# Gated linear attention and routed experts on one core: x's statistics and norm moved behind the score levels, two score levels copied by ScalarE, gather before scatter

### What is the reference?

```python
x = x + gla(layernorm(x))      # x: 8 sequences x 512 tokens x 256
#   q = silu(x@wq), k = sigmoid(x@wk), v = x@wv, f = 1-k, sign from cumsum of sign(f-0.5)
#   S = S*f + k v ;  o = (q*scale) S ;  gate, layernorm, @wo        (2 heads of 128)
x = x + ffn(layernorm(x))      # each of 4096 tokens: 1 of 8 experts, the argmax of x@centroids.T
#   alpha*(xs + relu(ln(xs)@w1[e].T + b1[e])@w2[e].T + b2[e]) + (1-alpha)*xs
```

### Which lines change?

- VectorE's `x_stats(nxt)` moves from between levels 2 and 3 to behind `states(b)`; ScalarE's `x_norm(nxt)` from behind the last `mix` to behind the second `gate_sigmoid`; GpSimd's `norm("x", nxt)` from the step's start to behind `double_norm(c)` (and `norm("o", b)`).
- The picks of levels 5 and 6 are no longer predicated copies by VectorE (two instructions each, 128 partitions), but plain copies by ScalarE of the blocks that the mask lets through: four of 32 partitions for level 5, two of 64 for level 6.
- For a tile, GpSimd computes the target rows, then starts the gather of tile n+4, then the scatter of tile n. The last sequence's `scatter_rows` comes after the fourth tile's turn instead of the third's.

```diff
+    MASKED = 5
...
 # GpSimd, step
                 if c is not None and b is not None:
                     need(pool, s_on, TJ, c, 0)
                     norm("o", c)
-                if nxt is not None:
-                    need(pool, s_xn, TJ, nxt, 0)
-                    norm("x", nxt)
                 if c is not None and number(c) > 0:
                     scatter_rows(before(c, 1))
...
                 if a is None:
                     need(pool, s_on, TJ, b, 0)
                     norm("o", b)
+                if nxt is not None:
+                    need(pool, s_xn, TJ, nxt, 0)
+                    norm("x", nxt)
...
 # GpSimd, tiles
-            def scatter(n):
+            def target(n):
                 p = n % SLOTS
                 pool.wait_ge(s_rows[p], 16 * (n // SLOTS) + 16)
                 pool.tensor_scalar(put_of[:, n:n + 1], gathered[p][:, 2 * D + 1:2 * D + 2], skip[:, n:n + 1], None, ALU.add).then_inc(s_put, 1)
+
+            def scatter(n):
+                p = n % SLOTS
                 pool.wait_ge(s_put, n + 1)
...
             def turn(n):
+                target(n)
+                if n + SLOTS < TILES:
+                    pool.wait_ge(s_put, n + 1)
+                    gather(n + SLOTS)
                 scatter(n)
-                if n + SLOTS < TILES:
-                    gather(n + SLOTS)
...
-            for n in range(3):
+            for n in range(4):
                 turn(n)
             scatter_rows(LAST_SEQ)
-            for n in range(3, NA - SLOTS):
+            for n in range(4, NA - SLOTS):
                 turn(n)
...
 # ScalarE
+            def wide_pick(b, l):
+
+                h = 2 ** l
+                need(act, s_lev, H * LEVELS, b, H * l + H)
+                if l == MASKED:
+                    need(act, s_at0, H, b, H)
+                for odd in range(2):
+                    for n in range(HALF // h):
+                        p0 = (2 * n + odd) * h
+                        scores = bank_l[l % 2][p0:p0 + h, :].rearrange("p (m two s) -> p m two s", m=PAIRS, two=2)[:, :, odd, n * h:(n + 1) * h]
+                        copy(strided(attn_t[b.par][p0:p0 + h, :], (P if odd else h) + n * 2 * h, [2 * P, PAIRS], [1, h]), scores).then_inc(s_wide, 1)
...
                 for l in (5, 6):
                     for h in range(H):
                         of(b, mix, l, h)
-                of(nxt, x_norm)
+                of(b, wide_pick, 5)
                 of(a, q_sigmoid, 1)
+                of(b, wide_pick, 6)
                 of(b, k_tok_copies)
...
                 of(a, gate_sigmoid, 1)
 
+                of(nxt, x_norm)
                 of(a, mix, 0, 0)
...
 # TensorE, outputs (and before the first tile)
-                need(pe, s_pick, 2 * LEVELS, b, 2 * LEVELS)
+                need(pe, s_pick, 2 * MASKED, b, 2 * MASKED)
+                need(pe, s_wide, 6, b, 6)
...
 # VectorE, step
                     of(b, update, l, 0)
-                    if l > 0:
+                    if 0 < l <= MASKED:
                         of(b, pick, l - 1)
                     of(b, update, l, 1)
...
                 level(2)
-                of(nxt, x_stats)
                 level(3)
...
                 level(6)
-                of(b, pick, 6)
...
                 of(b, states)
+                of(nxt, x_stats)
                 if nxt is None:
                     early_tables()
```

More of the change, by code:

```diff
@@ L297, in build_program @@
         s_pick = sem("level_picked")
+        s_wide = sem("wide_levels_picked")
         s_k7 = sem("k_transposed")
@@ L698, in _ @@
         def _(act):
-            start_at_one(act, [s_mix, s_xn, s_f, s_on, s_xnt, s_k, s_qs, s_g1, s_v, s_gate, s_kt, s_ont, s_x1t, s_alpha, s_zn, s_base, s_xl, s_hr])
+            start_at_one(act, [s_wide, s_mix, s_xn, s_f, s_on, s_xnt, s_k, s_qs, s_g1, s_v, s_gate, s_kt, s_ont, s_x1t, s_alpha, s_zn, s_base, s_xl, s_hr])
             act.dma_start(wg1_sb.rearrange("p (c n) -> p c n", c=DC), wg1.rearrange("(c p) n -> p c n", p=P)).then_inc(s_wvg, 16)
@@ L890, in _ @@
             act.wait_ge(s_small, 64)
-            need(act, s_pick, 2 * LEVELS, LAST_SEQ, 2 * LEVELS)
+            need(act, s_pick, 2 * MASKED, LAST_SEQ, 2 * MASKED)
             gains(tile(0))
@@ L919, in level @@
                 need(pe, s_mix, 2 * H * LEVELS, b, 2 * (H * l + h + 1))
-                need(pe, s_pick, 2 * LEVELS, b, 2 * max(l - 1, 0))
+                if l <= MASKED + 1:
+                    need(pe, s_pick, 2 * MASKED, b, 2 * max(l - 1, 0))
                 for m in range(h * PAIRS // H, (h + 1) * PAIRS // H):
@@ L1201, in _ @@
             pe.wait_ge(s_w2, 16 * E)
-            need(pe, s_pick, 2 * LEVELS, c, 2 * LEVELS)
+            need(pe, s_pick, 2 * MASKED, c, 2 * MASKED)
+            need(pe, s_wide, 6, c, 6)
             turn(tile(0))
@@ L1255, in pick @@
                 else:
-                    need_apart(dve, s_pick, 2 * LEVELS, b, 2 * l)
+                    need_apart(dve, s_pick, 2 * MASKED, b, 2 * l)
                 for odd in range(2):
```

### What does the profiler show before the change?

How to read it: one execution, slowest core, us unless ns; L and a number is a source line. 1 busy time by engine, 2 the same in 40 slices (tenths; PEclk the granted TensorE clock), 3 DMA queues, 4 the chain that set the end, 5 groups by cost and what they waited for, 6 DMA issues and landing times.

```text
span 648.4 us, 12299 instructions
## 1 busy us (share of the span) xinstructions
PE 593.3 (92%) x3638; PEld 501.8 (77%) x3639; DVE 346.1 (53%) x941; ACT 281.5 (43%) x679; POOL 260.8 (40%) x390
## 2 busy tenths in 40 slices
PE   3888999899999999997789979999999999999991
PEld 2556677686877768776789969988899999998981
DVE  2196895959689695998743354222233322332230
ACT  3454556767665775755352412222222223222220
POOL 7715153553918455463433251332222332233311
PEclk9898999999999999996989999999999999999997
DMA  9910010110403011111696573655554565555200
GB/s 323 407 36 32 2 65 1 66 66 3 131 1 99 1 65 33 67 33 49 173 357 195 179 244 99 222 188 190 192 176 178 186 217 202 176 182 187 112 21 1
DMA packets 25188, 83.60 MB, mean 129 GB/s; under 512 B 3822, under 2 KB 13424, under 8 KB 18993
## 3 DMA queue, kind: packets, MB, share of 16 engines
q1 hardware_dynamic: 16896, 59.57, 26.6%
q0 software_dynamic: 7552, 22.89, 10.4%
q10 hardware_dynamic: 688, 0.52, 0.3%
HBM read 70.35 MB, written 13.53 MB: 129 GB/s over the span
## 4 chain that ended last, share of the span: by engine, by line
PE 76%; DVE 10%; issue 4%; POOL 3%; DMA 3%; ACT 1%; DVEq 0%; ACTq 0%; POOLq 0%
PE bank_l L1176 20%; PE bank_a L1160 19%; PE bank_a L936 7%; PE bank_l L924 6%; PE bank_a L965 5%; DVE arena L1250 4%; PE bank_c L1039 3%; DMA arena<-rows_by_expert,take_idx 2%; PE bank_b L1016 2%; DVE arena L1261 2%; PE bank_a L981 2%; PE bank_a L974 2%; PE bank_b L1015 2%; PE bank_c L1056 2%; PE bank_b L1002 2%
## 5 line engine op out<-in xcount | busy, mean ns | idle before, releaser
L1160 PEld LDWEIGHTS bank_a<-masks,arena 128*128 128x128 f32 x1248 | 146.5, 194 | 1.7
L1548 DVE TENSOR_TENSOR arena<-bank_a,b_col 128x512 f32<-128x512 f32 x78 | 53.9, 691 | 175.6 <-PE bank_a L1160 161.8
L1160 PE MATMUL bank_a<-masks,arena 128*128 128x128 f32 x1248 | 147.2, 277 | 0.0
L1176 PE MATMUL bank_l<-w_sb,arena 128*128 x624 | 143.4, 383 | 4.0 <-issue 3.0
L1176 PEld LDWEIGHTS bank_l<-w_sb,arena 128*128 128x128 f32 x624 | 116.5, 192 | 20.7 <-issue 6.4
L670 POOL DMA_INDIRECT out<-k_mix,put_of x39 | 41.1, 1055 | 178.8 <-DVE k_mix L1562 172.3
L924 PEld LDWEIGHTS bank_l<-arena,k_mix 128*128 128x128 f32 x448 | 65.5, 198 | 45.8 <-ACT k_mix L705 33.4
L880 ACT ACTIVATE arena<-arena 128x512 f32<-128x512 f32 x78 | 44.9, 622 | 106.2 <-PE bank_l L1176 104.6
L1250 DVE TENSOR_TENSOR arena<-arena 128x256 f32<-128x256 f32 x224 | 88.2, 437 | 5.1 <-PE bank_l L924 5.0
L924 PE MATMUL bank_l<-arena,k_mix 128*128 128x128 f32 x448 | 73.5, 290 | 12.4 <-DVE arena L1261 10.6
L936 PE MATMUL bank_a<-arena 128*128 128x512 f32 x160 | 82.0, 612 | 0.0
(11 more groups left out here) (150 smaller groups left out, 771.0 us busy)
## 6 DMA issues: line engine op xcount, KB each, us to landing
arena<-w SPq DMA_DIRECT2D x39, 1024.0 KB, 4.8
arena<-x SPq DMA_DIRECT2D x16, 512.0 KB, 5.6
w_sb<-w SPq DMA_DIRECT2D x8, 1024.0 KB, 14.3
arena<-b SPq DMA_DIRECT2D x1, 1024.0 KB, 14.1
arena<-rows_by_expert,take_idx POOLq DMA_INDIRECT x39, 3.7
out<-k_mix,put_of POOLq DMA_INDIRECT x39, 4.1
rows_by_expert<-arena POOLq DMA_INDIRECT x32, 4.8
arena<-wk SPq DMA_DIRECT2D x1, 256.0 KB, 3.9
```

The costliest lines, as they stand in the source:

```text
L1160: m = pe.matmul(bank_a[k // 4][:, k % 4 * P:(k % 4 + 1) * P], w1_now[t.par][:, i * F + k * P:i * F + (k + 1) * P], xl_t[t.par % 2][:, i * ...
L1176: m = pe.matmul(bank_l[p][:, 0:D], h_act[:, k * P:(k + 1) * P], w2_sb[:, bass.ds(e * (FC * D) + k * D, D)], start=(k == 0), stop=(k == FC ...
L1548: dve.tensor_tensor(h_sb[:, n * 512:(n + 1) * 512].rearrange("p (k t) -> p k t", t=P), bank_a[n][:, :].rearrange("p (k t) -> p k t", t=P), ...
```

### How fast was the old version?

| | |
|---|---|
| time, median of 3 runs | 653.22 us (652.31 to 654.06) |
| profiled execution: its own time, its span | 650.17 us, 648.4 us |
| TensorE matmul busy | 593.3 us (92%) |
| TensorE weight load busy | 501.8 us (77%) |
| VectorE, ScalarE, GpSimd busy | 346.1 us (53%), 281.5 us (43%), 260.8 us (40%) |
| chain that ended last | PE 76%, DVE 10%, issue 4%, POOL 3%, DMA 3%, ACT 1% |
| L1261, predicated copies (pick), 112 | 520 ns each |
| L705, ScalarE copies 128x128 (mix), 224 | 310 ns each |
| L609, scatters of rows by expert, 32 | 1172 ns each |
| mean granted TensorE clock | 0.975 of full speed |

### What did the forecast say?

TensorE was taken to set the time in the steps over sequences, 37.27 us each, and hardly to wait in the tile loop. Sum: 653.2 - 3.7 - 1.3 + 1 - 1.7 = 647.5 us, range 643.5 to 651.5 us.

### What happened to the run time?

Run time went down by 3.3%.

The kernel after takes 630.97 us (629.77 to 632.57, 4 runs) against 652.76 us before on the same chip: a ratio of 0.9665, 95% interval 0.9638 to 0.9692, 21.8 us less. The profiled executions took 630.98 and 650.17 us, with spans of 629.2 and 648.4 us. The one of before lies 2.6 us under its median, so the traces account for 19.2 us.

The account below looks back on a forecast made before the run.

Parts of the forecast that it names:

- 0.3 us for steps 0 and 1 together: Start of the steps over sequences: step 1 may give 1.3 us, while step 0 adds 1 us.
- Five full steps give 0.74 us each: Steps 2 to 6: TensorE's 0.74 us gap ahead of level 4, waiting for VectorE's predicated copy, goes; 3.7 us less.
- The wide copies take the place that the norm had: ScalarE in a step: six copies of levels 5 and 6, an estimated 1.8 us, fill the moved norm's old place.
- The rival that the prediction named: ScalarE's late wide copies and norm delay key copies or level 0's mixes 1 us in eight steps: 656 us; slower 0.08.
- Step 0 adds 1 us: Step 0: no other work hides the moved norm, and GpSimd's small operations stand ahead of the queries; 1 us more.
- I take 1.7 us: Last sequence's row scatter, between third and fourth tile: GpSimd holds back a gather by some 4.7 us; 1.7 us less.
- Gather before scatter gives nothing: Tile loop: TensorE hardly waits, 4.0 us idle over 624 matmuls, mostly issue, so GpSimd's new order gains nothing.

### Why was the prediction wrong?

The forecast was 647.5 us (643.5 to 651.5), a gain of 5.7 us; 630.97 us was measured, a gain of 21.8 us. The direction was right, the size was not. Of the 19.2 us between the traces the prediction had 3.7 us for steps 2 to 6 (measured 5.5), 0.3 us for steps 0 and 1 together (4.6), nothing for steps 7 and 8 (1.3), 1.7 us for the wait behind the last row scatter (4.0) and nothing for the rest of the tiles (3.6).

**Main cause of the outcome.** Two separate sets of TensorE waits went: those for VectorE and ScalarE, which did the next x's statistics and norm ahead of work that TensorE needed, and those for gathers that GpSimd started late. In the traces (19.2 us apart) 11.6 us come from the steps over sequences and 7.6 us from the tiles. Timed on their own, the two changes to the steps gave 13.2 us (ratio 0.9798, interval 0.9715 to 0.9882; 11.2 us by the medians), and the two changes to GpSimd's order 11.0 us (0.9831, interval 0.9755 to 0.9907; 9.6 us by the medians).

**"Five full steps give 0.74 us each": right gap, too small a sum.** The gap ahead of level 4 went. But steps 2 to 6 fell from 187.43 to 181.89 us, 5.5 us and not 3.7 us: step 3 also had 1.08 us ahead of the key transposes, which a reading of step 5 alone did not show, and steps 4 to 6 gave 0.80 us each. TensorE in step 3 of the kernel before:

```profile
129.46 0.87 PE L989 MATMUL bank_b<-ident,arena 128*128 128x128 f32 x6 [1.08 <-DVE arena L1250]
```

**"The wide copies take the place that the norm had": right, and more important than it was made.** The six copies take 1.90 us where 1.8 us was estimated. The prediction gave them no part in the gain. With x's statistics and norm moved alone, a step takes 36.85 us, because VectorE's pick of level 5 and a lengthened update make the key transposes wait 0.33 us. With ScalarE's copies alone it takes 38.02 us, more than the 37.28 us of before, because norm and copies together delay the key copies by 0.66 us. With both it is 36.48 us. The rival that the prediction named, ScalarE holding up the key copies, is thus real, but only where the norm stays.

**"Step 0 adds 1 us": wrong sign.** Before, ScalarE ran the next x's norm between the two q sigmoids; VectorE's second q product and with it TensorE's v projection waited 1.92 us:

```profile
24.25 2.29 PE L965 MATMUL bank_a<-arena 128*128 128x256 f32 x6 [1.92 <-DVE arena L1416]
```

The prediction looked only at what the moved norm would now delay, not at what it had delayed. It does delay the first mixes, at the end of step 0, by 1.53 us of TensorE time. But step 0 takes 21.0 to 22.4 us in the three profiles with the move and 21.9 to 24.1 us in the five without, 1.5 us less on average, and steps 0 and 1 together take 54.9 to 56.8 us with it and 57.8 to 59.6 us without: 3.3 us less on average, where the prediction summed to 0.3 us less. TensorE's idle time in these two steps is 1.8 us less on average (3.9 to 4.3 us where it was 5.5 to 6.6 us). The rest of the 3.3 us is work that took less time, and that goes with the clock: in step 0 it was granted at 0.93 in four of the five profiles without the move and at 1.00 in all three with it. In the pair before and after the difference is 4.6 us, and a part of it that no run separates may be the clock alone: with unchanged steps, step 0 took 23.80 us at a clock of 0.93 (1.92 us idle) and 21.87 us at 1.00 (1.24 us idle).

**"I take 1.7 us" for the scatter between the third and fourth tile: less than half of what went.** The order was read rightly, but the wait was guessed from a digit of a slice and not read. It was 4.52 us, because the gather of tile 7, held back by four row scatters and a tile's scatter, then also took 6.01 us to land where the median is 3.7 us. Behind the wait TensorE ran at a granted clock of 0.82, and the next tile took 9.23 us in place of 7.24 us. With the row scatter moved alone, behind the fourth tile's turn, tiles 6 to 9 fell from 28.40 to 24.76 us, and the whole time by 4.6 us. By the Trainium skill (TensorE: Matmul & The Clock Gate, Part 1) the lower clock is the default and activity releases it; the trace agrees, the clock being 1.00 up to the idle time and back at 1.00 a tile later.

**"Gather before scatter gives nothing": wrong.** With the gather put first alone the time fell by 3.5 us (0.9946, interval 0.9905 to 0.9988). The group of 624 matmuls has 4.0 us of idle time, of which the prediction said that TensorE hardly waits, and the row transposes' waits for gathers are in another group. From tile 9 to 38 the five profiles with the scatter first take 215.2 to 216.7 us, the three with the gather first 211.8 to 213.6 us: 3.3 us on average. Before, two tiles waited for gathered rows outright, one by 0.45 us of TensorE and one by 0.29 us of its weight load. More of the idle time stands ahead of the down projection of such a tile and is put down to "issue". Tile 14 of the kernel before:

```profile
441.04 0.20 PEld L1148 LDWEIGHTS bank_b<-ident,arena 128*128 128x128 f32 x2 [0.29 <-DMA arena<-rows_by_expert,take_idx]
442.12 3.72 PE L1176 MATMUL bank_l<-w_sb,arena 128*128 x16 [0.64 <-issue]
```

These gaps too go with gathers that land late. From tile 9 on the eight profiles have 36 of 0.15 us or more ahead of a down projection; at each of them the tile's rows had landed less than 0.5 us before its transposes began, and no tile whose rows landed over 0.6 us before has one. With the scatter first the rows land 0.92 to 0.98 us before the transposes at the median and five or six tiles have such a gap; with the gather first they land 1.28 to 1.30 us before, and two to four have one. What TensorE's queue does in these gaps no run shows.

### What carries over to other kernels?

Price a move on an in-order engine from both sides: what the moved work will delay at its new place, and what it delayed at its old one, in the first and last steps too and not only in a steady one. Two moves that make room for each other have to be priced together: here one alone gave 6.5 us, the other alone cost 2.5 us, and both together gave 13.2 us by the ratio of times (11.2 us by the medians). Read the idle time of the first instruction behind every semaphore of the part that the diff touches; a digit of a slice is no size.

### What did the runs show of the hardware?

- VectorE's update of 128x256, with both inputs in SBUF, takes 0.42 us at the median and 1.26 us when GpSimd's first decay product (128x512 outputs, 1.16 us) has started just before it. In before this met the updates in step 3 (2.36 us for two) and not in steps 4 to 6, where GpSimd was still scattering rows. By the Trainium skill (SBUF — State Buffer, section on the two separate sides) the two engines share a port pair as an exclusive lock, and a VectorE operation with two SBUF inputs waits for a GpSimd operation that reads SBUF and started first; the trace agrees, an update that started 0.18 us after GpSimd's operation, in the kernel with x's statistics and norm moved alone, ending 0.28 us after it.
- A wait of TensorE is paid twice when the clock falls: 4.52 us idle, then 2.0 us more for the next tile. A shortened wait (3.43 us) still had the next tile at a clock of 0.74, taking 10.21 us. A wait of 1.16 us in the kernel after left the clock at 1.00.
- ScalarE's short copies out of PSUM: four of 32x128 took 1.13 us and two of 64x256 took 0.77 us, 0.28 and 0.39 us each, where VectorE's predicated pick of 128x256 took 0.52 us on average.
- With identical code steps 0 and 1 took 57.80 to 59.58 us in four profiles, with the granted clock of step 0 between 0.93 and 1.00.
